# Side-by-side value tiles, a later start of GpSimd's weight subtractions, and constant matmuls placed elsewhere, in a fused convolution-attention, attention and expert kernel

### What is the reference?

```python
# first stage: 12 heads of 16 columns, q k v from 1x1 and depthwise 3x3 convolutions, each normalised
attn = softmax(q * scale @ k.T + rel_h + rel_w)
o = attn @ v + q                      # per head
x = x + (o_all_heads @ w_proj.T + b_proj)
# second stage: layer norm of x over the channels, 8 heads with relative positions
t = x + attention(layer_norm(x))
# third stage: gate, best 2 of 8 experts, each relu(t @ w1.T + b1) @ w2.T + b2
out = t + experts(layer_norm(t))
```

### What was edited?

- The values of a head now stand in one weight tile with the high part in the 16 columns of the head in one half of the 128 and the low part in the same place of the other half. One matmul gives both products, so a head takes four (two key tiles x high and low probabilities) where it took six. A bank now holds four heads (a quad), so there are three groups of sums, finishing operations and projections, and the projection weights are laid out with each quad's rows twice, loaded over the place of the first weights.
- GpSimd: the zeroing of the value tiles is half as large and stands before its wait for the first constants; the subtractions for expert 0 wait for the layer norm's two outputs.
- `keep_warm`: two before the last centring matmul, one in heads 0, 1, 2, 3, 5, 7, 9 and 11 (before: two, two, one, one in heads 0 to 3), and three plus three behind the projection, the second three after the statistics (before: five).
- The projection of quads 0 and 1 stands before the values of the last head.

```diff
         xtok = sb("xtok", 128, TT, CH)
-        wqkv = sb("wqkv", KC, NK, 3 * CH)
+        wqkv_tile = sb("wqkv", 128, NK, 3 * CH)
+        wqkv = wqkv_tile[0:KC, :, :]
+        wp4 = wqkv_tile[:, :, :].rearrange("p k c -> p (k c)")[:, 0:QUADS * CH].rearrange("p (g c) -> p g c", g=QUADS)
         cst0, cst1 = sb("cst0", 128, N_CST0), sb("cst1", 128, N_CST1)
         cols, rows = sb("cols", 128, N_COLS), sb("rows", 128, N_ROWS)
         relx = [sb("relx0", 128, 2, (2 * IMG - 1) * G0), sb("relx1", 64, 2, (2 * IMG - 1) * (HEADS0 - G0))]
-        wp = sb("wp", 128, 2, CH)
         w1cat = sb("w1cat", KC, NK, 2 * HEADS1 * DK + HEADS1 * DV)
...
-        def values_of(part, jt, h):
-            at = part * VP + (jt * HEADS0 + h) * 128
+        def values_of(jt, h):
+            at = (jt * HEADS0 + h) * 128
             return parts[:, at:at + 128]
-        def value_columns(part, jt, g):
-            at = part * VP + (jt * HEADS0 + g * G0) * 128
-            return parts[:, at:at + GH[g] * (128 + HD0)].rearrange("p (h x) -> p h x", x=128 + HD0)[:, :, 0:HD0]
+        def value_columns(part, jt, middle):
+            quads = range(1, 2) if middle else range(0, 3, 2)
+            at = (jt * HEADS0 + 4 * quads[0]) * 128 + 64 * (part ^ middle)
+            tile = parts[:, :]
+            return bass.AP(tile.tensor, tile.offset + at, [tile.ap[0], [2 * 4 * 128, len(quads)], [128 + HD0, 4], [1, HD0]])
+
+        def value_tokens(jt, middle):
+            tokens = bank[V_BANK][:, jt * CH:(jt + 1) * CH].rearrange("p (g h d) -> p g h d", g=QUADS, d=HD0)
+            return tokens[:, 1:2, :, :] if middle else tokens[:, 0:3:2, :, :]
+
+        def rows_of_high(g):
+            return slice(64, 128) if g == 1 else slice(0, 64)
...
         TILE_BANK = [1, 2, 3, 4, 5]
-        SCORE_BANK, PT_BANK, O0_BANK, ROW_BANK = [3, 4, 5], [6, 7], [1, 0], 5
-        PROJ_BANK = [2, 6]
+        SCORE_BANK, PT_BANK, O0_BANK, ROW_BANK = [3, 4, 5], [6, 7], [1, 2, 0], 5
+        PROJ_BANK = [3, 4]
         U_BANK, V_BANK = [6, 0, 7], 2
...
                         sp.dma_start(relt[g][:, it, a, :, :].rearrange("p k h -> p (k h)"), src).then_inc(S[f"rel_in{g}"], 16)
+                if g == 0:
+                    sp.wait_ge(S["qkv_done"], len(QKV_ORDER))
+                    for quad, at in enumerate((0, 64 * 2 * CH, CH)):
+                        src = bass.AP(wp_d.tensor, at, [[0, 2], [2 * CH, 4 * HD0], [1, CH]])
+                        sp.dma_start(wp4[:, quad, :], src).then_inc(ld["wp"], 16)
             sp.dma_start(wout[:, :, :], wout_d).then_inc(ld["wout"], 16)
...
                 pool.memset(pad[T][:, :, :], 0.0).then_inc(S["pads_zeroed"], 1)
+            pool.memset(parts[:, 0:VP].bitcast(fp32), 0.0).then_inc(S["vpad_zeroed"], 1)
             pool.wait_ge(ld["cst0"], 16)
...
                 pool.tensor_scalar(kscale[g][:, :], cols[0:CONV_M[T], c:c + 2], float(HD0) ** -0.5, 1.0, ALU.mult, ALU.mult).then_inc(S["kscale_done"], 1)
-            pool.memset(parts[:, 0:2 * VP].bitcast(fp32), 0.0).then_inc(S["vpad_zeroed"], 1)
             pool.tensor_scalar(rcbm[:, :], one_of_head, cols[:, C_RCB:C_RCB + 1], 1.0,
...
                 zero_low(e)
+                if e == 0:
+                    pool.wait_ge(S["ln_xn"], TT)
                 split_w1(e)
...
             def reciprocal_sums(g):
-                dve.wait_ge(S["p_done"], TT * (G0, HEADS0)[g])
-                heads = slice(G0 * g, G0 * g + GH[g])
+                dve.wait_ge(S["p_done"], TT * 4 * (g + 1))
+                heads = slice(4 * g, 4 * (g + 1))
                 dve.reciprocal(rrec0[:, :, heads], rsum0[:, :, heads]).then_inc(S["rrec_done"], 1)
                 dve.wait_ge(S["rrec_done"], g + 1)
-                if g == 1:
-                    dve.wait_ge(S["rrow_ps"], 1)
-                dve.tensor_copy(rrep[:, :, 0:GH[g] * HD0].rearrange("p t (h d) -> p t h d", d=HD0),
-                                rrec0[:, :, heads].unsqueeze(3).broadcast_to([128, TT, GH[g], HD0])).then_inc(S["rrep_done"], 1)
+                if g:
+                    dve.wait_ge(S["rrow_ps"], g)
+                for half in range(2):
+                    dve.tensor_copy(rrep[:, :, 64 * half:64 * (half + 1)].rearrange("p t (h d) -> p t h d", h=4),
+                                    rrec0[:, :, heads].unsqueeze(3).broadcast_to([128, TT, 4, HD0])).then_inc(S["rrep_done"], 1)
             def finish_heads(g):
-                n = GH[g] * HD0
-                dve.wait_ge(S["o_done"], (G0, HEADS0)[g])
+                dve.wait_ge(S["o_done"], 4 * (g + 1))
                 dve.wait_ge(S["rrow_done"], g + 1)
-                dve.tensor_tensor((oT0, oT1)[g][:, :], bank[O0_BANK[g]][0:n, 0:TOK], rrow[g][0:n, :], ALU.mult).then_inc(S["on_done"], 1)
+                dve.tensor_tensor(oT[g], bank[O0_BANK[g]][:, 0:TOK], rrow[g], ALU.mult).then_inc(S["on_done"], 1)
                 dve.wait_ge(S["on_done"], g + 1)
-                dve.tensor_tensor((oT0, oT1)[g][:, :], (oT0, oT1)[g][:, :], (q0, q1v1)[g][0:n, :], ALU.add).then_inc(S["oT_done"], 1)
+                high = rows_of_high(g)
+                queries = q1v1[0:64, :] if g == 2 else q0[high, :]
+                dve.tensor_tensor(oT[g][high, :], oT[g][high, :], queries, ALU.add).then_inc(S["oT_done"], 1)
...
                     pe.wait_ge(S["pT_done"], h - 1)
-                if h < 4:
-                    keep_warm(2 if h < 2 else 1, ident, cst0[:, 0:TOK], PT_BANK[h % 2])
+                if h < 3 or h % 2:
+                    keep_warm(1, ident, cst0[:, 0:TOK], PT_BANK[h % 2])
                 pe.wait_ge(S["p_done"], TT * (h + 1))
...
                     pe.wait_ge(S["vlo_done"], 2 * TT)
-                g, hh = divmod(h, G0)
-                terms = [(jt, p, v) for p, v in ((0, 0), (0, 1), (1, 0)) for jt in range(TT)]
-                for n, (jt, p, v) in enumerate(terms):
-                    if n == 2 * TT:
+                g = h // 4
+                for part in range(2):
+                    if part:
                         pe.wait_ge(S["pT_done"], h + 1)
-                    last = mm(bank[O0_BANK[g]][:, 0:TOK], values_of(v, jt, h), pT0[:, h % 2, p, jt, :],
-                              start=(hh == 0 and n == 0), stop=(hh == GH[g] - 1 and n == len(terms) - 1))
+                    for jt in range(TT):
+                        last = mm(bank[O0_BANK[g]][:, 0:TOK], values_of(jt, h), pT0[:, h % 2, part, jt, :],
+                                  start=(h % 4 == part == jt == 0), stop=(h % 4 == 3 and part == jt == 1))
                 last.then_inc(S["o_done"], 1)
             def sum_rows(g):
-                pe.wait_ge(S["rrep_done"], g + 1)
+                pe.wait_ge(S["rrep_done"], 2 * (g + 1))
                 if g == 0:
                     pe.wait_ge(S["nrm_done"], 5)
-                n = GH[g] * HD0
-                for it in range(TT):
-                    last = tr(bank[ROW_BANK][0:n, g * TOK + it * 128:g * TOK + (it + 1) * 128], rrep[:, it, 0:n], ident)
+                if g == 2:
+                    pe.wait_ge(S["rrow_done"], 1)
+                for it in range(TT):
+                    last = tr(halves(ROW_BANK, TOK)[:, g % 2, it * 128:(it + 1) * 128], rrep[:, it, 0:128], ident)
                 last.then_inc(S["rrow_ps"], 1)
             def project_out(g):
-                pe.wait_ge(ld["wp"], 16)
+                if g == 0:
+                    pe.wait_ge(ld["wp"], 16 * QUADS)
+                    pe.wait_ge(S["nscore_done"], TT * HEADS0)
                 pe.wait_ge(S["oT_done"], g + 1)
                 for it in range(TT):
-                    last = mm(bank[PROJ_BANK[it]][:, 0:CH], (oT0, oT1)[g][:, it * 128:(it + 1) * 128], wp[0:GH[g] * HD0, g, :], start=(g == 0), stop=(g == 1))
-                    if g == 1:
+                    last = mm(bank[PROJ_BANK[it]][:, 0:CH], oT[g][:, it * 128:(it + 1) * 128], wp4[:, g, :], start=(g == 0), stop=(g == QUADS - 1))
+                    if g == QUADS - 1:
                         last.then_inc(S["proj_done"], 1)
+            pe.wait_ge(S["u_act"], 1)
+            keep_warm(2, ident, cst0[:, 0:TOK], 6)
             centred(4)
...
                 transpose0(h)
-                if h == G0 + 1:
-                    sum_rows(0)
+                if h in (5, 9):
+                    sum_rows(h // 4 - 1)
             values0(HEADS0 - 2)
-            sum_rows(1)
-            values0(HEADS0 - 1)
+            sum_rows(QUADS - 1)
             project_out(0)
             project_out(1)
+            values0(HEADS0 - 1)
+            project_out(2)
             tr(bank[BROW_BANK][0:EXPERTS * HT, 0:128], cols[:, C_B1:C_B1 + EXPERTS * HT], ident).then_inc(S["brow_ps"], 1)
-            keep_warm(5, ident, cst0[:, 0:TOK], 0)
+            keep_warm(3, ident, cst0[:, 0:TOK], 0)
+            pe.wait_ge(S["ln_aggr"], TT)
+            keep_warm(3, ident, cst0[:, 0:TOK], 0)
```

More of the change, by code:

```diff
@@ L34 @@
 RELTOK = [2 * NREL * n for n in GH]
+QUADS = HEADS0 // 4
 COLS_PER_TILE = 12
@@ L138, in build @@
```

(37 more changed lines are left out.)

### What does the profiler show before the change?

The page is one execution under the profiler, slowest core; times in us unless marked ns, Lnnn a source line. Parts: engine busy times, 40 slices in busy tenths (PEclk is TensorE's granted clock), DMA queues, the critical chain, the costliest instruction groups (busy, mean ns, idle before and its releaser), DMA issues.

```text
span 177.1 us, 2904 instructions
## 1 busy us (share of the span) xinstructions
PE 161.2 (91%) x1003; PEld 138.7 (78%) x1003; DVE 120.8 (68%) x284; ACT 91.7 (52%) x216; POOL 90.2 (51%) x113
## 2 busy tenths in 40 slices
PE   7699399899999997299999999999799999999993
PEld 5378157468878885078899889799799999999992
DVE  0648959968767786826657764638469967978753
ACT  2125221768677776036579873537536376752600
POOL 4399993747658438703245649200956168380000
PEclk9999969999999999858999999999999999999998
DMA  5970013003810000053000026004446777420001
GB/s 165 282 210 0 2 57 116 29 6 74 291 76 0 4 0 0 0 185 131 2 0 4 2 51 261 0 4 140 182 169 163 222 243 197 140 114 2 4 0 44
DMA packets 6158, 15.81 MB, mean 89 GB/s; under 512 B 1368, under 2 KB 3456, under 8 KB 6144
## 3 DMA queue, kind: packets, MB, share of 16 engines
q1 hardware_dynamic: 5856, 15.17, 27.1%
q10 hardware_dynamic: 288, 0.45, 0.8%
HBM read 14.62 MB, written 0.96 MB: 88 GB/s over the span
## 4 chain that ended last, share of the span: by engine, by line
PE 75%; DVE 10%; DMA 6%; ACT 3%; POOL 2%; issue 1%; SPq 1%; ACTq 0%; DVEq 0%; POOLq 0%
PE bank L1285 15%; PE bank L1309 9%; PE bank L1071 6%; PE bank L983 5%; PE bank L1310 4%; PE bank L1172 4%; PE bank L951 4%; DMA cols<-in_cols 3%; PE bank L1059 3%; PE bank L1044 3%; DVE lnw L777 3%; DVE acc L629 2%; DMA wraw<-in_wexp 2%; PE bank L1141 2%; PE bank L1205 2%; PE bank L1179 2%
## 5 line engine op out<-in xcount | busy, mean ns | idle before, releaser
L333 POOL TENSOR_TENSOR wsplit<-wraw,wsplit 128x768 fp32r<-128x768 f32 (+2 forms) x18 | 35.3, 1980 | 30.4 <-ACT wsplit L406 18.3
L1285 PE MATMUL bank<-xparts,wsplit 128*128 128x256 f32 x240 | 31.0, 285 | 1.0 <-ACT wsplit L406 0.9
L1285 PEld LDWEIGHTS bank<-xparts,wsplit 128*128 128x128 f32 x240 | 29.4, 191 | 1.7 <-ACT wsplit L406 1.2
L1309 PE MATMUL bank<-wsplit,parts 128*128 128x384 f32 x96 | 27.7, 358 | 0.0
L406 ACT ACTIVATE wsplit<-wraw 128x1536 fp32r<-128x1536 f32 (+1 forms) x16 | 20.9, 1325 | 10.4 <-PE bank L1310 7.3
L320 POOL TENSOR_TENSOR attn<-relt 128x256 f32<-128x256 f32 x24 | 18.6, 799 | 12.9 <-DVE nmax L721 9.5
L1310 PE MATMUL bank<-wsplit,parts 128*128 128x192 f32 x96 | 24.0, 250 | 0.0
L582 ACT ACTIVATE parts<-bank 128x512 fp32r<-128x512 f32 x24 | 14.3, 597 | 13.5 <-PE bank L1285 13.4
L1310 PEld LDWEIGHTS bank<-wsplit,parts 128*128 128x128 f32 x96 | 18.3, 191 | 0.0
L1309 PEld LDWEIGHTS bank<-wsplit,parts 128*128 128x128 f32 x96 | 18.1, 188 | 0.0
L923 DVE SCALAR_TENSOR_TENSOR x<-bank,tokw,x 128x192 f32<-128x192 f32 x32 | 13.2, 417 | 7.0 <-PE bank L1310 6.1
(11 more groups left out here) (191 smaller groups left out, 317.4 us busy)
## 6 DMA issues: line engine op xcount, KB each, us to landing
wraw<-in_wexp SPq DMA_DIRECT2D x8, 768.0 KB, 5.0
wraw<-in_wexp SPq DMA_DIRECT2D x8, 576.0 KB, 4.9
cst<-in_cst SPq DMA_DIRECT2D x1, 544.0 KB, 7.8
rel_products<-ubuf SPq DMA_DIRECT2D x2, 248.0 KB, 2.0
wqkv<-in_wqkv SPq DMA_DIRECT2D x1, 432.0 KB, 5.8
cst<-in_cst ACTq DMA_DIRECT2D x1, 376.5 KB, 4.8
w1cat<-in_w1cat SPq DMA_DIRECT2D x1, 336.0 KB, 7.0
wout<-in_wout SPq DMA_DIRECT2D x1, 288.0 KB, 3.0
```

Of the source, the lines that this page charges most:

```text
L333: pool.tensor_tensor(w[:, 1, a:b], wraw[0:p, e % 2, a:b], w[:, 0, a:b].bitcast(fp32), ALU.subtract).then_inc(S[done], 1)
L1285: last = mm(halves(UP_BANK[u % 4], TOK)[:, i, :], wt, x[:, :], start=(n == 0), stop=(n == len(terms) - 1))
L1309: mm(y, h_hi[:, e % 2, hh, t], w[:, :, c], start=(hh == 0), stop=False)
```

### How fast was the old version?

| | |
|---|---|
| time, median of 3 runs | 177.89 us (176.4 to 178.7) |
| the profiled execution | 178.92 us, span 177.1 us |
| granted TensorE clock, mean | 0.969 |
| TensorE matmul busy | 161.2 us, 91% of the span |
| VectorE, ScalarE, GpSimd busy | 120.8, 91.7, 90.2 us |
| share of TensorE in the chain that ended last | 75% |

### What happened to the run time?

Run time went down by 4.6%.

The changed kernel takes 169.61 us, the median of 4 runs (168.67 to 170.16), where the kernel before took 178.29 us beside it (4 runs, 176.4 to 178.73): ratio 0.9536, 95% interval 0.9473 to 0.96, 8.7 us less. The profiled execution took 168.67 us with a span of 166.8 us and a mean granted clock of 1.0. It is the shortest of its four, that of the kernel before (178.92 us) a long one, so the two traces differ by 10.3 us of span.

What follows compares the result with a forecast made beforehand. TensorE was taken to bound the head loop, VectorE's normalisations behind GpSimd's subtractions the stretch after the merge. Gains of 1.5 + 3.8 + 2.8 = 8.1 us, less about 0.4, gave likeliest 170.2 us, range 167.6 to 173.8.

Steps and rivals of the forecast that it cites:

- The normalisations are blocked by GpSimd's subtractions, and holding these back gives 3.8 us: Behind the merge: VectorE's two normalisations, seemingly blocked by GpSimd's weight subtractions, fall from 4.68 to about 0.8 us, giving 3.8 us.
- Full clock behind it gives 2.0 + 0.8 us: Behind the normalisations: TensorE at full clock runs eight projections in 1.7, not 3.75 us, sixteen after in 3.4, not 4.21.
- GpSimd ends just as its results are wanted: 0.4 us lost: At the second attention: GpSimd's six us of subtractions end just as its low parts are wanted, costing about 0.4 us.
- The rival, that the moved subtractions would block the VectorE copies behind them as well: Behind the normalisations: copies of transposed activations and queries blocked until about 77 us; time about 177 us; given little chance.
- The head loop and its end give 1.5 us: TensorE's head loop: 3.7 us fewer value matmuls, against 0.9 of constants and about 1.0 of sums and projections; counted 1.5.

### Why the prediction held, and where steps of it missed

The forecast was 170.2 us, from 177.89 us, and 169.61 us came. The main cause of the measured outcome is the order of GpSimd's work: the kernel before with nothing but the two changes of order (zeroing of the value tiles first, weight subtractions behind the layer norm) took 169.67 us, ratio 0.9516, against 0.9536 for the whole change. Point by point:

- *The normalisations are blocked by GpSimd's subtractions, and holding these back gives 3.8 us.* Right: 4.68 us became 0.68 us, 4.0 us less. With this one wait added to the kernel before, the stretch from the first scores to the end of the span went from 141.2 to 135.8 us; with this one wait taken out of the finished kernel the time went from 169.61 to 172.89 us. The same instruction without GpSimd beside it was there to be read in the trace of before, in the layer norm ahead of the experts (duration in ns, minimum, median, maximum):

```profile
L777 DVE TENSOR_SCALAR lnw<-x,lmv,lrstd x2: 1046/2374/3702, 69.6 to 73.2; 128x192 f32<-128x192 f32 x2
L777 DVE TENSOR_SCALAR lnw<-lnw,lmv,lrstd x2: 373/376/380, 112.0 to 112.3; 128x192 f32<-128x192 f32 x2
```

- *Full clock behind it gives 2.0 + 0.8 us.* Right: 2.6 us between the marks (8.8 to 11.4 us ahead). But the full clock there can be had in two ways. With only the hold added to the kernel before, its profiled execution had it; and with both orders undone but the rest of the change in place it was there too (projections 1.97 us) although the block was back, and the kernel took 175.97 us. That this overlap is why packing and constants are worth 2 us alone and nothing on top of the orders is read from these traces; which of the two does it was not tested. The new constants do not always hold the clock either: with only the hold taken out of the finished kernel it was 0.50 from 65 to 68 us of the profiled execution.
- *GpSimd ends just as its results are wanted: 0.4 us lost.* The mechanism was right, the term too small: 0.9 us. TensorE waits for GpSimd's low parts until 76.23 us, because GpSimd now does 6.17, 0.96 and 2.90 us in a row behind the normalisations.
- *The rival, that the moved subtractions would block the VectorE copies behind them as well:* it did not come. They read PSUM, and took 0.42 and 0.48 us beside the subtractions, as long as without them.
- *The head loop and its end give 1.5 us, as TensorE bounds it: 3.7 us of value matmuls less, 0.9 us of constants and about 1.0 us of sums and projections more.* This step failed in its terms. From the first transposes to the normalisations the changed kernel takes 30.4 us, the kernel before 29.8 us: 0.6 us lost, and the same 30.4 us stand in two more traces of kernels with the packed values. The chain of waits shows where it went. Six value matmuls took 0.91 us and four take 0.67, so two less save 0.24 us a head and 2.9 us in all, not 3.7. Of the constants fourteen matmuls stand in this stretch where eight did, 1.3 us more (the first head, ahead of it, has two less). The projections on the chain take 1.9 instead of 0.6 us, as two groups now stand ahead of the last head's values, and the transposes of the sums 0.4 us more. That alone eats the 2.9 us; the remaining 0.5 us are waits for VectorE, which has a third group of sums, copies and finishing steps to do. TensorE still bounds most of the loop: 26.0 of the 30.4 us of the chain are its own. With four of the constants (1.7 us) taken out the stretch got only 0.6 us shorter, the chain went over ScalarE and VectorE there, and the time did not move (169.84 us). No run took work off VectorE or ScalarE.
- *What the forecast did not see:* the zeroing of the value tiles. I read that GpSimd was busy from 10 to 20 us and took it for work off the path. It held a product of VectorE for 3.7 us; with the zeroing alone moved in the kernel before, the first scores began 4.2 us earlier, in the changed kernel 5.0. With the zeroing put back in the finished kernel, at its old place and old length, the time was 173.22 us, 3.6 us more.

So the time was near the forecast partly by luck. In the traces the terms that the forecast named come to about 5 us (4.0 + 2.6 - 0.9 - 0.6), where it had 7.7; 5.0 us came ahead of the first scores, most of it by the zeroing, which it did not have, and the distance in the runs (8.7 us) is less than that of the two traces (10.3).

The rule behind both blocks stands in the Trainium skill, "SBUF — State Buffer", section "Who interferes with whom": VectorE and GpSimd share a pair of SBUF ports, a VectorE copy or tensor_scalar between SBUF tensors can take the pair, and whichever of the two comes second waits for the whole instruction of the other. The traces agree that VectorE is held up until GpSimd is done, with 4.37 against 0.67 us and 4.68 against 0.68 us; at the normalisations it waited for more than the one instruction that was under way (below). They agree as well with its statement that an operation with at most one SBUF input outside those modes does not contend (0.42 us from PSUM).

Open: what set off the stretches of half clock. With the zeroing moved in the kernel before, TensorE had 0.50 of its clock from 33 to 46 us in the profiled execution, behind a gap of about 0.7 us, and the kernel took 179.41 us; with both orders moved the same was seen in one execution of 176.09 us, while three others took 168.8 to 169.9 us. The changed kernel showed none in its trace and its four runs lie within 1.5 us, but with the two constants at the front taken out it had the full clock in the traced execution as well. Whether the constants make the time steadier is not shown.

### What carries over to other kernels?

Read the duration of one VectorE instruction against the same instruction elsewhere in the trace; where it is several times longer and ends with a GpSimd instruction, move the GpSimd work by one wait or one line, ahead of a DMA wait or behind the step it holds up. GpSimd work off the critical path is not free as long as VectorE works between SBUF tensors beside it. Before taking matmuls out of a loop that TensorE bounds, time the smaller group itself (here four took 0.67 us where six took 0.91) and add up what goes back into the same stream: here constants, a third group of sums and projections standing ahead of the last head's values took all of it, and VectorE, already busy for 75 to 79% of the loop, was near enough to take more.

### What did the runs show of the hardware that was not expected?

- The block lasts to the end of the GpSimd instruction, whenever it began: the zeroing ended at 20.46 us and VectorE's product at 20.61 us; in another run 19.48 and 19.62 us, with the product 2.64 us long instead of 4.37 us. What a long GpSimd instruction costs so depends on when the two happen to begin, and differs between executions of the same code.
- With several GpSimd instructions in a row the block can last longer than the one under way: the first normalisation began at 69.56 us, GpSimd's second subtraction ended at 70.54 us and its third at 73.13 us, and the normalisation ended at 73.26 us, 3.70 us long where the same instruction takes 0.38 alone.
- A two-input addition of VectorE, both inputs in SBUF, is held up too: 0.42 us alone, 1.76 us beside the subtractions. It began at 63.02 us, GpSimd's first subtraction ended at 64.50 us, and it ended at 64.78 us, so it had to wait for one of them only.
- TensorE stood idle for 0.7 us in all between 29 and 33 us in four traces. In two of them 13 us at half clock followed, in the other two none. An idle stretch of 2.31 us ahead of the layer norm was followed by 0.50 from 65 to 68 us in one trace and by the full clock in another.
